# A four-layer mixer, expert and attention kernel: intermediates kept in PSUM, small VectorE operations in other forms, all queues laid out anew, loads reordered

## The chip, the cores and the metric

One Trainium2 chip, all 8 cores. Each core runs the same program on its own two of 16 sequences; no core talks to another. The metric is the device time in microseconds of the slowest core, as the median over runs. The profile is of one execution, on its slowest core.

## The reference, cut to what matters

Each sequence has 256 rows of 128 numbers, x. Six steps follow one another, each of which reads the layer-normalised rows n(x) and adds its result to x:

```
layer 0   x += experts16(n(x))        # top 2 of 16 experts, inner width 88, softmax gates
layer 1   x += mixer(n(x))            # state-space block with a causal convolution of 4 taps
layer 2   x += experts16(n(x))        # same weights as layer 0
layer 3   x += experts8(n(x))         # top 2 of 8 experts of width 256, sigmoid gates, and a shared one
layer 4   x += attention(n(x))        # 16 heads of 8 numbers, rotary positions, slopes, causal
layer 5   x += experts8(n(x))         # same weights as layer 3

experts16:  p = softmax(n Wg'); the two largest, made to sum to 1
            out = sum_e gate_e * (silu(n W1[e]) * (n W3[e])) W2[e]
mixer:      dt = softplus(n Wdt');  A_t = -exp(A_log) dt
            xBC = prelu(conv(n Win')) ; Y = state-space scan of xBC in blocks with decays exp(cumsum A_t)
            out = layernorm(gelu(n Win2') * Y) W3'
attention:  q, k rotated (x1 cos - x2 sin, x1 sin + x2 cos); softmax(q k' + slope * distance) v
```

All products are wanted in float32 accuracy. The kernel gets it from float16 pairs: a high part and a low part (the number minus its high part), three products for one.

## The kernel before, in words

Rows lie on the 128 partitions, two tiles of 128 rows for each of the two sequences q = 0, 1. The order of stages is BOUNDS: experts of layer 0 for q = 0, then 1; mixer for 0, 1; experts of layer 2; experts of layer 3; attention; experts of layer 5. Each stage begins with *rows*: VectorE takes mean and variance (L953, L959, L962), GpSimd the power -0.5 (rstd, L619), VectorE the shift (L976), ScalarE normalises (xn, L770), TensorE transposes (L1284), ScalarE and VectorE cut high and low part (L777, L982).

An expert *step* is two tiles of 128 inner columns. TensorE makes gate and up products (L1324) into two PSUM banks; ScalarE applies silu (L793, or tanh in the steps listed in BY_TANH, with VectorE's L1042 and L1052 completing it); VectorE multiplies (L1053; in layers 0 and 2 also by the spread gates, L1072); ScalarE cuts the high part (hhi, L802), GpSimd the low one (hlo, L652); TensorE multiplies down (L1377). In layers 3 and 5 VectorE adds each expert with its gate to x (L1101); in layers 0 and 2 PSUM collects all and the gates are spread by a product with a 0/1 matrix (L1359). A stage of layers 0 and 2 has 6 steps, one of layers 3 and 5 nine.

The *routing* (L985 to L1032) is a chain of small VectorE instructions: the two largest logits, their places, comparisons with a table of expert numbers (experts), a power on GpSimd (L626), a reciprocal, products. In layers 0 and 2 GpSimd then makes the gates and cuts them in three bfloat16 parts with seven linked instructions (L640 to L645), and TensorE transposes these (L1314).

The *mixer* of a sequence goes through a ring of three PSUM banks in the order of MIX_ORDER: step sizes (dt), the two convolution products (bc, xc), cumulative sums (cum), g, decays (seg0, seg1), u2, yd, yoff, and the last transposes and product. A use of a bank may begin when the use three places earlier has been released (ring_wait). The softplus is an exponential and a logarithm on ScalarE (L808, L810), each with a table load. The four taps of the convolution weights are formed ahead by TensorE (L1399).

The *attention* of a sequence goes through two double banks (PAIR_ORDER), released in the same manner: projection, rotary products (L1212), their sum (L1220), high part (L856), low part (L1223), spreading over 32-row groups (L1506, L1512), first scores with maxima by VectorE (L1233), a transpose of the maxima (L1194 to L1197, L1522 to L1527), second scores, exponentials (L882, L884), low parts (L706 on GpSimd, L1244 on VectorE), weighted sums (L1596).

Every engine works through one queue in order. That order is written by hand as a table AT of due times, one list for each kind of work; interleave() merges the generators of an engine by these numbers, and nothing else of them reaches the chip. Semaphores alone order work between engines. On VectorE, `ch.link` issues an instruction and lets the pipe drain before the next.

Loads are issued on SP's queue (L563 to L579) and three on ScalarE's. The weights of layers 3 and 5 are converted in nine pieces of 768 columns during the mixer (L732, L733 on ScalarE, L612 on GpSimd).

## Time and profile before

| | |
|---|---|
| median of 3 runs | 273.72 us (273.48 to 274.91) |
| the profiled execution | 273.04 us |
| its span on the slowest core, first to last instruction | 271.3 us |
| spans of the eight cores | 268.5 to 271.3 us |
| mean granted TensorE clock of the cores | 0.924 to 0.949 |
| busy: TensorE, VectorE, ScalarE, GpSimd | 222.8, 184.7, 156.7, 134.1 us |
| HBM read | 11.62 MB, nearly all in the first 41 us |

The busy time of an engine is the union of its instructions; the rest of the span it waits or issues. The granted clock is 1.00 at 2.4 GHz and 0.50 at 1.2 GHz.

### The profile page before, as it was taken

The numbers are of one execution on the slowest core, as the hardware profiler recorded it, in microseconds if no ns is written. First come the engines' busy times: TensorE is split into PE (matmuls) and PEld (weight loads), VectorE is DVE, ScalarE is ACT, GpSimd is POOL, SyncE is SP. The second block draws the span as 40 slices with busy tenths as digits, with TensorE's granted clock in tenths as the row PEclk, the third lists the DMA queues.
The fourth block names the chain that finished last, engine by engine and source line by source line (L and its number), as shares of the span: only waits on it lengthen the run. The fifth ranks groups of instructions, "written<-read, shape, count | busy, mean of one in ns | idle before, by whom it ended". The sixth has DMA issues, their size and how long they took to land. (4 is left out here: it accounts for less than half of the span.)

```text
span 271.3 us, 6321 instructions; the slowest of 8 cores (268.5 to 271.3 us)
## 1 busy us (share of the span) xinstructions
PE 222.8 (82%) x2398; PEld 172.7 (64%) x2398; DVE 184.7 (68%) x492; ACT 156.7 (58%) x265; POOL 134.1 (49%) x152
## 2 busy tenths in 40 slices
PE   0468997997398979789999899889968857999893
PEld 0246774966275759568897697466634536898782
DVE  2477748598557767677767778871783896468663
ACT  3346987988246644265665462778224576465450
POOL 2233587748814346555756542366012382356553
PEclk9999999999677979999999999995795995799999
DMA  5999970000000004000000000000000000000000
GB/s 143 295 237 288 347 254 4 0 2 0 1 2 0 0 2 155 4 0 4 0 2 2 1 2 0 2 2 0 2 1 2 4 1 2 0 2 2 21 2 19
DMA packets 7022, 12.29 MB, mean 45 GB/s; under 512 B 2256, under 2 KB 5072, under 8 KB 6480
## 3 DMA queue, kind: packets, MB, share of 16 engines
q1 hardware_dynamic: 6560, 11.00, 13.3%
q10 hardware_dynamic: 432, 0.88, 1.3%
q8 instruction: 19, 0.31, 0.5%
q14 instruction: 11, 0.09, 0.1%
HBM read 11.62 MB, written 0.26 MB: 44 GB/s over the span
## 5 line engine op out<-in xcount | busy, mean ns | idle before, releaser
L652 POOL TENSOR_TENSOR work_mem<-work_mem 128x512 f16<-128x512 f32 (+1 forms) x60 | 68.1, 1136 | 61.7 <-ACT work_mem L802 61.6
L802 ACT ACTIVATE work_mem<-work_mem 128x512 f16<-128x512 f32 (+1 forms) x60 | 36.7, 612 | 33.8 <-DVE work_mem L1053 19.2
L793 ACT ACTIVATE work_mem<-set 128x512 f32<-128x512 f32 (+1 forms) x60 | 34.6, 577 | 24.3 <-PE set L1324 19.7
L1053 DVE TENSOR_TENSOR work_mem<-work_mem,set 128x512 f32<-128x512 f32 (+1 forms) x53 | 35.5, 669 | 16.7 <-PE set L1324 15.1
L1377 PE MATMUL bO<-w2F1hi,work_mem 128*128 128x128 f16 x288 | 28.3, 222 | 2.5 <-DVE x L1101 2.4
L706 POOL TENSOR_TENSOR seq_mem<-work_mem,seq_mem 128x1024 f16<-128x1024 f32 x8 | 17.2, 2148 | 18.1 <-ACT seq_mem L884 18.1
L1101 DVE SCALAR_TENSOR_TENSOR x<-bO,rgate,x 128x128 f32<-128x128 f32 x64 | 19.3, 344 | 6.5 <-PE bO L1377 6.4
L1377 PEld LDWEIGHTS bO<-w2F1hi,work_mem 128*128 128x128 f16 x288 | 20.0, 99 | 4.2 <-DVE x L1101 3.3
L619 POOL TENSOR_TENSOR rstd<-vpe,neghalf 128x2 f32<-128x2 f32 x12 | 8.9, 740 | 27.9 <-DVE vpe L962 27.8
L1072 DVE TENSOR_TENSOR work_mem<-work_mem,set 128x512 f32<-128x512 f32 (+1 forms) x24 | 15.4, 641 | 5.5 <-PE set L1359 4.8
L1377 PE MATMUL bO<-w2F0hi,work_mem 128*128 128x128 f16 x176 | 16.9, 219 | 1.9 <-POOL work_mem L652 1.4
L1233 DVE TENSOR_REDUCE stage_mem<-set 128x8 f32<-128x1024 f32 x12 | 14.5, 1220 | 5.3 <-PE set L1491 5.2
L1324 PE MATMUL set<-xhi,w1gF1hi 128*128 128x256 f16 x72 | 14.7, 288 | 3.7 <-DVE work_mem L1042 3.6
L882 ACT ACTIVATE work_mem<-set 128x1024 f32<-128x1024 f32 x12 | 12.3, 1027 | 8.2 <-PE set L1491 8.2
L770 ACT ACTIVATE xn<-x,shift,rstd 128x128 f32<-128x128 f32 x24 | 10.5, 485 | 11.0 <-DVE shift L976 10.8
L1324 PE MATMUL set<-xhi,w1uF1hi 128*128 128x256 f16 x72 | 14.6, 287 | 1.8 <-DVE work_mem L1053 1.8
L1324 PE MATMUL set<-xhi,w1gF1lo 128*128 128x256 f16 x72 | 14.7, 288 | 0.0
L1324 PE MATMUL set<-xlo,w1gF1hi 128*128 128x256 f16 x72 | 14.5, 285 | 0.0
L1324 PE MATMUL set<-xlo,w1uF1hi 128*128 128x256 f16 x72 | 14.5, 285 | 0.0
L1324 PE MATMUL set<-xhi,w1uF1lo 128*128 128x256 f16 x72 | 14.5, 285 | 0.0
L1377 PEld LDWEIGHTS bO<-w2F0hi,work_mem 128*128 128x128 f16 x176 | 12.2, 98 | 3.4 <-POOL work_mem L652 1.7
L1284 PE MATMUL bT<-ident,xn 128*128 128x128 f32 x20 | 4.7, 322 | 11.6 <-ACT xn L770 11.6
(258 smaller groups left out, 586.9 us busy)
## 6 DMA issues: line engine op xcount, KB each, us to landing
conv_mem<-convw_dram SPq DMA_DIRECT2D x1, 2304.0 KB, 11.5
stage_mem<-w1g_dram SPq DMA_DIRECT2D x1, 1152.0 KB, 10.0
stage_mem<-w1u_dram SPq DMA_DIRECT2D x1, 1152.0 KB, 12.3
stage_mem<-w_dram SPq DMA_DIRECT2D x1, 1152.0 KB, 14.9
conv_mem<-spreadm_dram SPq DMA_DIRECT2D x1, 512.0 KB, 3.6
stage_mem<-w1g_dram SPq DMA_DIRECT2D x1, 448.0 KB, 8.8
stage_mem<-w1u_dram SPq DMA_DIRECT2D x1, 448.0 KB, 9.6
stage_mem<-w_dram SPq DMA_DIRECT2D x1, 448.0 KB, 6.4
```

Source lines behind the costliest of these rows:

```text
L652: pool.tensor_tensor(ehh[1][:, g % HHDEEP, 0:w], eh[:, g % HDEEP, 0:w], ehh[0][:, g % HHDEEP, 0:w], ALU.subtract)\
L706: pool.tensor_tensor(plo[:, n % PRING, :], pt[:, n % PTRING, :], phi[:, n % PRING, :], ALU.subtract).then_inc(S["plo_pool"], 1)
L770: ins = act.activation(xn[:, t, :], x[:, t, :], ACT.Identity, scale=rstd[:, t:t + 1], bias=shift[:, t:t + 1])
L793: act.activation(eact[:, g % 2, 0:st.width], gate_bank[:, 0:st.width], func, scale=scale).then_inc(S["e_act_ready"], 1)
L802: act.activation(ehh[0][:, g % HHDEEP, 0:w], eh[:, g % HDEEP, 0:w], ACT.Copy).then_inc(S["e_hhi_ready"], 1)
L882: act.activation(pt[:, n % PTRING, :], src, ACT.Exp, scale=AD ** -0.5)
L1053: return dve.tensor_tensor(dst, act_of(g), up, ALU.mult)
L1072: dve.tensor_tensor(dst, act_of(g), spread_gates[:, 0:st.width], ALU.mult).then_inc(S["e_h_ready"], 1)
L1101: ins = dve.scalar_tensor_tensor(row, down_half[:, t * P:(t + 1) * P], rgate[:, st.stage, t, e:e + 1], row, ALU.mult, ALU.add)
L1233: dve.tensor_reduce(dst, pair_of(q, name)[:, :].rearrange("p (h k) -> p h k", k=P), AX, ALU.max, negate=True)\
L1324: ins = nc.tensor.matmul(dst[:, half * SEQ:(half + 1) * SEQ], W[name, st.kind][p][:, t * P:(t + 1) * P], xs[r][:, tok], start=n == 0 and h ...
L1377: ins = nc.tensor.matmul(down_half[:, t * P:(t + 1) * P], ehh[p][:, g % HHDEEP, half * SEQ + t * P:half * SEQ + (t + 1) * P], W["w2", st.k ...
```

## The change

1. *VectorE's small instructions.* Shift, logits limit, power inputs, conversions of the indices, comparisons with the expert numbers, gate weights: `tensor_tensor` and multi-column `tensor_scalar` or `tensor_copy` between SBUF tensors become reductions over a last axis of one or two, or `tensor_scalar` with columns of one element as scalars. Expert numbers lie in a table of three rows with a spare column each; comparison and weight are one instruction. Epsilon, one and the logits' limit lie as constants beside the numbers that they are reduced with. The gates of layers 0 and 2 are finished by VectorE; GpSimd keeps four of its seven instructions there.
2. *Intermediates in PSUM.* The biased convolution outputs, the softplus and its sum, the decays, the state-space sum and the rotated queries and keys are written back into their bank and read there; the bank is released by the last of these readers. yoff and yd change places in the ring.
3. *Functions.* The exponential of the softplus and that of A_log are powers on GpSimd.
4. *Order.* The whole table AT is replaced; first4 comes before second0 in PAIR_ORDER; BY_TANH is a fixed list.
5. *Loads.* The router weights of layers 0 and 2 come second, the second sequence's rows fourth, the convolution weights (with a semaphore of their own) ahead of the small mixer loads, the router weights of layers 3 and 5 after them; expert numbers, the small identity and the last piece of w2 move to ScalarE's queue. Five more small memsets.

```diff
-        MIX_ORDER = ["dt", "bc", "xc", "cum", "g", "seg0", "seg1", "u2", "yd", "yoff", "hnT", "my"]
-        PAIR_ORDER = ["project", "spread0", "spread1", "first0", "first1", "first2", "max0", "first3", "second0", "first4", "first5",
+        MIX_ORDER = ["dt", "bc", "xc", "cum", "g", "seg0", "seg1", "u2", "yoff", "yd", "hnT", "my"]
+        PAIR_ORDER = ["project", "spread0", "spread1", "first0", "first1", "first2", "max0", "first3", "first4", "second0", "first5",
...
-        BY_TANH = [g for g in range(len(STEPS)) if any(a <= AT["act"][g] <= z for a, z in TANH_TIMES)]
+        BY_TANH = [10, 11, 42, 43, 44, 45, 46]
...
             sp.dma_start(x[:, 0:ST, :], x_dram[:, 0]).then_inc(x_loaded[0], 16)
+            load(sp, "wr0", wr["F0"], wr0_loaded)
             load(sp, "ident", ident, ident_loaded)
-            load(sp, "wr0", wr["F0"], wr0_loaded)
+            sp.dma_start(x[:, ST:2 * ST, :], x_dram[:, 1]).then_inc(x_loaded[1], 16)
             load_first(sp, "w1g", 1)
-            sp.dma_start(x[:, ST:2 * ST, :], x_dram[:, 1]).then_inc(x_loaded[1], 16)
             load_first(sp, "w1u", 1)
             load_first(sp, "w2", 0)
-            for n, dst in ROUTER:
-                load(sp, n, dst, router_loaded)
-            load_first(sp, "w2", 1)
+            load(sp, "convw", convw, conv_loaded)
+            load(sp, "win1", win1, conv_loaded)
             for n, dst in MIXER_LOADS:
                 load(sp, n, dst, mixer_loaded)
+            for n, dst in LATE_ROUTER:
+                load(sp, n, dst, late_router_loaded)
...
-                    for k in range(2):
-                        chain(pool.tensor_tensor(eq[:, k, :, :], eq[:, k, :, :], fgw[:, q, :, k:k + 1].broadcast_to([P, ST, E0]), ALU.mult))
-                    chain(pool.tensor_tensor(gate[:, :, :], eq[:, 0, :, :], eq[:, 1, :, :], ALU.add))
-                    chain(pool.tensor_copy(part[0], gate[:, :, :]))
+                    chain(pool.tensor_copy(part[0], gate[:, q]))
...
+            def step_powers(q):
+                yield AT["mpow"][q]
+                t = slice(q * ST, (q + 1) * ST)
+                pool.wait_ge(S["dtc_ready"], q + 1)
+                pool.tensor_tensor(de[:, t, :], euler[:, 0:1, 0:1].broadcast_to([P, ST, HEADS]), dtc[:, t, :], ALU.pow).then_inc(S["e_ready"], 1)
...
+            load_first(act, "w2", 1)
...
-                act.activation(de[:, t, :], dtc[:, t, :], ACT.Exp).then_inc(S["e_ready"], 1)
...
-                act.activation(sp_[:, t, :], de[:, t, :], ACT.Ln, bias=1.0).then_inc(S["sp_ready"], 1)
+                act.activation(dt_part(q, 1), de[:, t, :], ACT.Ln, bias=1.0).then_inc(S["sp_ready"], 1)
...
-                    act.activation(decay[q][:, t, :], ring_of((f"seg{t}", q))[:, :], ACT.Exp, scale=-1.0).then_inc(ring_sem((f"seg{t}", q)), 1)
+                    bank = ring_of((f"seg{t}", q))
+                    act.activation(bank, bank, ACT.Exp, scale=-1.0).then_inc(S["decay_ready"], 1)
...
-                    dve.scalar_tensor_tensor(shift[:, t], mv[:, t, 0], -1.0, rstd[:, t], ALU.mult, ALU.mult).then_inc(S["r_shift_ready"], 1)
+                    for t in seq_tiles(q):
+                        ins = dve.tensor_scalar(shift[:, t:t + 1], mv[:, t, 0:1], rstd[:, t:t + 1], -1.0, ALU.mult, ALU.mult)
...
-                    ch.link(dve.tensor_scalar(rgw[:, :, :], rpout[:, :, :], 2.0 * WSCALE ** 2, 2.0 * WSCALE ** 2, ALU.mult, ALU.add))
-                    ch.link(dve.reciprocal(rgw[:, :, :], rgw[:, :, :]))
-                    for n in range(2):
-                        ch.add(dve.tensor_tensor(req[:, n, :, :], req[:, n, :, :], rgw[:, :, n:n + 1].broadcast_to([P, ST, E1]), ALU.mult))
...
+                        ch.link(dve.tensor_reduce(rgw[:, :, :], rpout[:, :, :, :], AX, ALU.add))
+                        ch.link(dve.reciprocal(rgw[:, :, :], rgw[:, :, :]))
+                        for t in range(ST):
+                            for n in range(2):
+                                ch.add(dve.tensor_scalar(rgw[:, t, n:n + 1], rgw[:, t, n:n + 1], 0.5 / WSCALE ** 2, None, ALU.mult))
+                        ch.join()
...
+                            ch.add(dve.tensor_scalar(req[:, t, 0:3 * k, n].rearrange("p (r k) -> p r k", r=3), table, rtopf[:, t, n:n + 1], rgw[:, t, n:n + 1],
+                                                     ALU.is_equal, ALU.mult))
...
-                dve.tensor_tensor(qk[:, :, :], rope[:, :, 0, :], rope[:, :, 1, :], ALU.add).then_inc(S["qk_summed"], 1)
+                dve.tensor_tensor(src[:, :, 0, :], src[:, :, 0, :], rope[:, :, :], ALU.add).then_inc(S["qk_summed"], 1)
...
-                dve.tensor_tensor(qks[q][:, :, 1, :], qk[:, :, :], qks[q][:, :, 0, :], ALU.subtract).then_inc(S["part_lo"], 1)
+                dve.tensor_tensor(qks[q][:, :, 1, :], src[:, :, 0, :], qks[q][:, :, 0, :], ALU.subtract).then_inc(pair_sem(q, "project"), 1)
```

The due times (here those of the row transposes, stage by stage) change like this:

```diff
-            "T": [7.3, 19.59, 42.07, 70.18, 78.02, 100.42, 110.5, 133.09, 147.62, 180.11, 195.87, 230.07],
+            "T": [8.71, 11.13, 40.89, 65.53, 71.77, 91.77, 102.06, 120.51, 137.19, 165.51, 185.9, 215.09],
```

## Rows read from the trace of the kernel before

**Rows 1.** the page (busy us, share; granted clock in slices); TensorE's first row:

```profile
PE 222.8 (82%) x2398; PEld 172.7 (64%) x2398; DVE 184.7 (68%) x492; ACT 156.7 (58%) x265; POOL 134.1 (49%) x152
PEclk9999999999677979999999999995795995799999
```

**Rows 2.** busy time by stretch (start:end, length, engines, clock): the low-clock stretches:

```profile
70.50:77.30 6.80, 4.76 (x26) 3.75 (x27) 3.42 (x7) 1.74 (x4) 2.87 (x3) 0.50 0.00 1
224.10:234.30 10.20, 9.07 (x112) 7.39 (x113) 5.86 (x13) 5.81 (x8) 2.40 (x3) 0.50 0.01 2
sum 41.00, PE 36.60 PEld 25.16 DVE 19.18 ACT 20.81 POOL 15.44; mean PE 6.10 PEld 4.19 DVE 3.20 ACT 3.47 POOL 2.57
```

**Rows 3.** timeline of PE (start, duration, work, [idle before]): the head, and stops at crossings:

```profile
8.70 0.66 PE L1284 MATMUL bT<-ident,xn 128*128 128x128 f32 x2 [8.70 <-ACT xn L770]
13.03 0.61 PE L1324 MATMUL set<-xlo,w1gF0hi 128*128 128x256 f16 x2 [1.96 <-DVE xlo L982]
66.50 0.40 PE L1377 MATMUL bO<-w2F0hi,work_mem 128*128 128x128 f16 x4 [1.01 <-POOL work_mem L652]
82.39 0.36 PE L1429 MATMUL set<-dd,later 128*128 128x4 f32 x2 [1.54 <-DVE dd L1120]
114.58 0.29 PE L1314 MATMUL bT<-identb,gparts 128*128 128x128 bf16 x2 [1.20 <-POOL gparts L645]
220.21 0.75 PE L1596 MATMUL bT<-va,seq_mem 128*128 128x9 f16 x24 [0.97 <-DVE seq_mem L1244]
```

**Rows 4.** timeline of PE: stops behind VectorE's small instructions:

```profile
44.75 0.39 PE L1359 MATMUL set<-gT,sel 128*128 128x256 bf16 x2 [1.10 <-DVE work_mem L1072]
73.63 0.69 PE L1284 MATMUL bT<-ident,xn 128*128 128x128 f32 x2 [1.25 <-ACT xn L770]
225.23 0.61 PE L1324 MATMUL set<-xhi,w1gF1hi 128*128 128x256 f16 x2 [3.49 <-DVE work_mem L1042]
254.10 0.39 PE L1324 MATMUL set<-xhi,w1uF1hi 128*128 128x256 f16 x2 [0.95 <-DVE work_mem L1053]
```

**Rows 5.** timeline of DVE: small instructions that took long:

```profile
71.21 1.45 DVE L976 SCALAR_TENSOR_TENSOR shift<-mv,rstd 128x2 f32<-128x2 f32 x1
220.32 1.76 DVE L1027 TENSOR_SCALAR rgw<-rpout 128x4 f32<-128x4 f32 x1
```

**Rows 6.** timeline of POOL: what ran at 71 us:

```profile
71.01 1.64 POOL L612 TENSOR_TENSOR w2F1lo<-stage_mem,w2F1hi 128x768 f16<-128x768 f32 x1
```

**Rows 7.** timeline of DVE: the start, and two small instructions in a row:

```profile
11.47 0.49 DVE L953 BATCH_NORM_STATS2 stats<-x 128x6 f32<-128x128 f32 x2 [3.22 <-DMA x<-x_dram]
16.54 0.16 DVE L1023 TENSOR_SCALAR fgw<-rpout 128x2 f32<-128x2 f32 x1
16.79 0.17 DVE L1024 RECIPROCAL fgw<-fgw 128x2 f32<-128x2 f32 x1
```

**Rows 8.** groups by line and shape (count, total us, mean ns, idle): tables and powers:

```profile
L810 ACT ACT_TABLE_LOAD x2 | 2.6, 1283 | 0.0
L810 ACT ACTIVATE sp_<-de 128x8 f32<-128x8 f32 x2 | 0.4, 208 | 0.0
L626 POOL TENSOR_TENSOR rpout<-euler,rpin 128x4 f32<-128x4 f32 x4 | 4.0, 1008 | 0.3
L626 POOL TENSOR_TENSOR rpout<-euler,rpin 128x2 f32<-128x2 f32 x4 | 2.8, 700 | 4.0 <-DVE rpin L1004 4.0
```

**Rows 9.** timeline of POOL: the first two of the seven gate instructions:

```profile
17.29 0.24 POOL L640 TENSOR_TENSOR feq<-feq,fgw 128x32 f32<-128x32 f32 x1 [1.84 <-DVE fgw L1025]
17.69 0.24 POOL L640 TENSOR_TENSOR feq<-feq,fgw 128x32 f32<-128x32 f32 x1 [0.16 <-issue]
```

**Rows 10.** groups by line and shape: VectorE with operands in SBUF, ScalarE's copy:

```profile
L1137 DVE TENSOR_SCALAR seq_mem<-work_mem,slope 128x512 f32<-128x512 f32 x2 | 1.5, 772 | 0.0
L1223 DVE TENSOR_TENSOR stage_mem<-work_mem,stage_mem 128x512 f16<-128x512 f32 x2 | 1.4, 688 | 0.1
L856 ACT ACTIVATE stage_mem<-work_mem 128x512 f16<-128x512 f32 x2 | 1.3, 630 | 3.8 <-DVE work_mem L1220 3.8
```

More of the change, by code:

```diff
@@ L38 @@
 SATURATED = 16.635532
+EXPERT_ROW = {"F0": 6, "F1": 4}
+EXPERT_TABLE = {kind: 3 * (k + 1) for kind, k in EXPERT_ROW.items()}
 FILL_START = 1
@@ L468, in build @@
-            "mixed": [191.19, 224.62],
-            "add": [191.99, 225.63],
+            "whi": [4.7, 7.0, 11.5, 14.5, 15.5, 16.18],
+            "wlo": [5.9, 8.32, 13.07, 16.92, 18.87, 24.19],
+            "rhi": [7.54],
+            "rlo": [8.93],
+            "mixhi": [28.0],
+            "mixlo": [29.6],
+            "tap": [24.71, 26.92, 29.35, 31.34],
+            "taphi": [26.92, 29.25, 31.56, 34.0],
+            "taplo": [27.51, 31.2, 32.08, 34.77],
+            "rate": [32.32],
+            "latehi": [38.0, 42.56, 45.41, 48.26, 51.6, 55.03, 59.12, 60.74, 62.36],
@@ new lines, in build @@
+            "hstats": [60.19, 82.17],
+            "hrstd": [62.34, 83.36],
+            "hn": [63.68, 84.49],
+            "hnT": [64.46, 85.27],
+            "hnTc": [65.58, 86.4],
+            "my": [66.21, 87.03],
+            "madd": [67.33, 88.15],
+            "bias": [137.15, 166.32],
+            "project": [139.42, 171.3],
+            "values": [143.15, 169.23],
+            "vcopy": [143.71, 172.99],
+            "vlo": [144.66, 174.05],
+            "rope": [140.96, 172.84],
+            "sum": [142.3, 174.55],
@@ L528, in wait_gate_bank @@
                 eng.wait_ge(S["e_act_ready"], g)
-        FILLS = 6 + 2 * NSEQ
+        FILLS = 11 + 2 * NSEQ
         scratch = sb("scratch", [P, 1])
@@ L717, in _ @@
             load(act, "sel0", sel, sel_loaded)
+            for n, dst in ROUTER:
+                load(act, n, dst, router_loaded)
+            load_first(act, "w2", 1)
             act.wait_ge(zeroed, FILLS)
@@ L875, in probabilities @@
                         wait_plo(act, n - PTRING)
-                        if n >= PRING:
+                        if n >= PRING and n not in DVE_PHI:
                             act.wait_ge(S["pv_done"], n - PRING + 1)
@@ new lines, in routing @@
+                    k = EXPERT_ROW[kind]
+                    at = 0 if kind == "F0" else EXPERT_TABLE["F0"]
+                    table = experts[:, at:at + EXPERT_TABLE[kind]].rearrange("p (r k) -> p r k", r=3)[:, :, 0:k]
+                    for t in range(ST):
+                        for n in range(2):
+                            ch.add(dve.tensor_scalar(req[:, t, 0:3 * k, n].rearrange("p (r k) -> p r k", r=3), table, rtopf[:, t, n:n + 1], rgw[:, t, n:n + 1],
+                                                     ALU.is_equal, ALU.mult))
@@ L1452, in mixer @@
                     if name == "yd":
-                        pe.wait_ge(S["xs_val"], q + 1)
-                        pe.wait_ge(S["mt_ready"], ST * (q + 1))
+                        for other in ("xc", "seg0", "seg1"):
+                            ring_wait(pe, (other, q), 1)
                         for t in range(ST):
@@ L1690 @@
     arrays["identb"] = np.eye(P).astype(bf)
-    arrays["experts"] = np.broadcast_to(np.arange(E0, dtype=np.float32), (P, NT, E0))
+    arrays["experts"] = np.broadcast_to(np.concatenate([(k * r + np.arange(k + 1)) for k in EXPERT_ROW.values() for r in range(3)]).astype(np.float32),
+                                        (P, sum(EXPERT_TABLE.values())))
     for name, e, i in (("sel0", E0, I0),):
```

387 lines of the change are left out of this document (193 added, 194 removed), and 62 rows, old and new, of the table AT.

## The prediction

> **What bounds the kernel now.** I read the page first, then the stretches by clock, then the timelines of TensorE and VectorE around each stop. TensorE is busy 222.8 us of the span of 271.3 us and no other engine over 184.7 us [rows 1], so the time is TensorE's work plus what TensorE waits for: 48.5 us. 8.7 us of that is the head, in which the first rows are loaded and normalised [rows 3]; it stays, and so does a short tail. The second thing in the page is its granted clock: it dips near slices 11 to 15 and 29 to 34 [rows 1]. By stretch, the clock is at the lower of its two levels (1.2 instead of 2.4 GHz, shown as 0.50) for 41.0 us, and TensorE is busy 36.6 us of that [rows 2]. Work that TensorE alone limits takes twice as long there. One of these stretches begins at 224.1 us, inside a stop of 3.49 us that ends at 225.23 [rows 2, 4]; another at 70.5, around the stop of 1.25 us that ends at 73.63 [rows 2, 4].
>
> The stops have three kinds. First, seven of them, from 0.68 to 3.49 us and 9.2 us together, stand behind small VectorE instructions that took far longer than their size; the first, the two longest and the last are [rows 4]. An L976 on 128x2 numbers took 1.45 us, an L1027 on 128x4 took 1.76 us [rows 5], where like-sized ones take 0.16 [rows 7]. At 71.21 the reason can be seen: GpSimd had begun a 1.64 us subtraction at 71.01 that ends at 72.65, and the L976 that began at 71.21 ends at 72.66 [rows 5, 6]. The small instruction waited for GpSimd's to end. Second, stops with one cause: 1.96 us at 13.03, 1.54 us at 82.39, 1.20 us at 114.58 [rows 3]. Third, six stops (first 1.01 us at 66.50, last 0.97 at 220.21, 6.1 us in sum) where a stage runs out while the next is late, which is a matter of order [rows 3].
>
> **The change, part by part.** The sum is made against the profiled execution's own time, 273.0 us (span 271.3 and 1.8 around it); the median of the runs is 273.7, 0.7 above it.
>
> *Small VectorE instructions in other forms, and intermediates in PSUM.* The instructions that waited (two SBUF tensors, or one whose elements are many) become reductions, one-element scalar forms, or tables with three rows, and the larger products read their ring bank. If they no longer wait, all seven stops close: +9.2 us. Bounds: 0 if the new forms wait too; 9.2 plus later consequences. The row nearest to the new forms is the reciprocal L1024, 0.17 us, on few elements beside GpSimd work elsewhere [rows 7]; I take 9.2.
> What they cost: there are 44 more VectorE instructions (12 in the shifts, 5 in each of four routings of 16 experts, 3 in each of four of 8). Two linked small ones stand 0.25 us apart, 16.54 to 16.79 [rows 7]; unlinked ones go closer. After the power, a routing of 8 experts grows by two linked steps, 0.5 us, four times 2.0 us; other expert steps stand ready on TensorE for half of it: 1.0 us lost. Bounds 0 and 2.0.
> The larger ones: a scalar form on 128x512 from SBUF takes 0.77 us, a two-tensor form 0.69 [rows 10], so nothing measured is lost by a bank as source; I take 0. The Trainium skill, page "VectorE: DVE Perf Modes", section "Why PSUM operands drop a tier", says that a PSUM operand shuts an instruction out of the mode that takes one tensor through both ports. By that rule the four scalar forms that move to a bank would lose some 0.35 us each, 1.4 us in all; the 0.77 us of the same form in SBUF does not show the faster mode.
>
> *Banks held longer.* The bank of the rotated queries and keys is now held until the low part is cut off, so the second spread waits for ScalarE's copy (0.63) and the subtraction (0.69) [rows 10]: 1.3 us later, per sequence. In the first, expert steps lie beside it; in the second, few do: 1.0 us lost (bounds 0 and 2.6). The state-space banks are released by an instruction that TensorE's next use needed anyway: 0.
>
> *Loads.* VectorE's queue stands 3.22 us on the second sequence's rows, with the first's low part behind it, and TensorE's stop of 1.96 us at 13.03 is that [rows 3, 7]. The second rows now go ahead of every large load of SP's queue: +2.0 us. The other cover is weights: the second gate chunk comes 128 KB later. Bounds 0 and 2.8. The convolution weights come before the small mixer loads, and the late router weights last; the former are what the tap products need, and other work hides the rest. Two tables move to ScalarE's queue, whose conversions wait for loads anyway. Five more small memsets end before the first rows land: 0.
>
> *Step sizes.* The exponential leaves ScalarE for a power on GpSimd. Before, a table load and the exponential, then a table load and the logarithm, 1.28 and 0.21 each: 2.98 us [rows 8]. Powers take 0.70 us on two columns and 1.01 on four [rows 8], so 0.155 us more a column and an estimated 1.63 on eight; then the logarithm, 0.21, if its table is loaded meanwhile: 1.84, or 3.12 if not. Taken: +1.1 us out of the stop of 1.54 at 82.39 [rows 3]; bounds -0.1 and +1.5. The rate's exponential saves two table loads, hidden.
>
> *Gate parts.* Three of GpSimd's seven instructions go, 0.40 us from start to start (17.29 to 17.69) [rows 9]: 1.2 us; VectorE takes up three steps more behind the power, about 0.8 us. Net 0.4 us at each of two stops, that of 1.20 at 114.58 and its like behind 17.29 [rows 3, 9]: +0.8; bounds -0.5 and +2.4.
>
> *Order.* All queues are laid out anew. Mixer, second expert stage and attention overlap more; the third kind of stop, 6.1 us, is what it can close. Two thirds: +4.0 us. Bounds -6 (an order that fits other durations: as many new stops as it closes) and +8 (idle of TensorE under 0.3 us too).
>
> *Clock.* Without the stop of 3.49 us I expect the low stretch of 224.1 to 234.3 gone: 9.07 us of busy time there would take half, +4.5 us [rows 2]. Bounds 0 and +9 (the stretch at 70.5 and one more, 4.76 us busy in the former).
>
> Sum: 9.2 - 1.0 - 1.0 + 2.0 + 1.1 + 0.8 + 4.0 + 4.5 = 19.6 us. 273.0 - 19.6 = 253.4 for the profiled execution, 254.1 for the median.
>
> **The rivals.**
> (a) The waits go, the clock does not follow. Three of the low stretches lie in the attention of the second sequence, where TensorE is thinly used; the change moves no work of TensorE there. Then 4.5 us stay, and the order gives 1 us only: 254.1 + 4.5 + 3 = 261.6. Against it: the page's dip at 224 begins with a stop that has a named cause.
> (b) The gain is larger: attention and second expert stage close up, the low stretch at 70.5 goes too (half of 4.76, 2.4 us) and idle crumbs give another 4: 247.7. For it: besides the head and the stops named, 20 us of idle are left (48.5 - 8.7 - 9.2 - 6.1 - 2.0 - 1.5 - 1.2). Against: 70.5 lies where one sequence's mixer ends and the next begins, a chain of dependent steps through four engines.
> (c) The waits for GpSimd only move: the large forms still there (low parts of probabilities, normalisation of the mixer) and GpSimd's own hold. Half the 9.2 us stays, and with it the clock: 254.1 + 4.6 + 4.5 + 4 = 267.2.
> (d) Slower: the order is out of step with the durations. Every queue is served in order, so a VectorE routing that ends late holds the gate sum behind it, and then TensorE, as at 225.23. If each of the four 8-expert routings and both attention parts opens a stop of 3.5 us (21 us), and three of these bring a low stretch like that of 224.1 (4.5 us each, 13.5), the 34.5 us outweigh the 19.6: 254.1 + 34.5 - 8.5 (order and clock terms counted already) = 280.1. It decides from about four such stops on. The Trainium skill, same page, section "Rules for kernel authors", speaks for it: keep the number of chained VectorE instructions small, since each one drains. The rows say that a step costs 0.25 us, too little unless the queue behind is tight.
>
> **How the numbers follow.** Chances: the forecast 0.47, (a) 0.20, (b) 0.16, (c) 0.10, (d) 0.05, no change 0.02. The predicted time is 254.1 us. The range takes in (b) below and (a) with 3 us of its order bound above: 247 to 265. What this measurement can tell from no change is about 0.5%, 1.4 us. Faster 0.93, same 0.02, slower 0.05.
>
> **What would show it.** L976's successor and the new routing rows at 0.15 to 0.2 us in every instance; no stop near 3.5 us behind the routing of the fifth layer; xlo of the first rows before 11 us; the step-size chain under 2 us; fewer than 35 us at the low clock; TensorE's idle near 35 us. I am wrong if small VectorE rows still reach 1 us, if the low clock still totals 40 us, or if new stops of over 1 us stand behind banks (second spread, taps, weights of the first stage).

## The result, and the profile after

The changed kernel takes 262.25 us (median; the kernel before 274.05 in the same comparison), a ratio of 0.9625 with a 95% interval of 0.9583 to 0.9667. It is faster by 3.8%, some 10.3 us. Some executions of every kernel run a few per cent longer at a lower clock, and the ratios, here and below, are of the executions free of that, so they can differ from the quotient of the medians. The forecast was 254.1 us, 19.6 less than before; the time lies inside the range, and rival (a) with 261.6 came nearest. So the question of this section and the next two is where the other 9.3 us of the sum went.

The page of the changed kernel (busy us, share of the span of 261.0; granted clock in 40 slices), against [rows 1]:

```profile
PE 219.3 (84%) x2398; PEld 171.9 (66%) x2398; DVE 178.6 (68%) x536; ACT 150.8 (58%) x258; POOL 134.4 (52%) x148
PEclk9997799999968999999999999997579599999999
```

Both profiled executions show core 6, so they can be put side by side. The span fell by 10.3 us, from 271.3 to 261.0. TensorE's busy time fell by 3.5, from 222.8 to 219.3, with the same 2398 matmuls: that is the clock. Its idle time fell by 6.8, from 48.5 to 41.7: the head (all that lies ahead of the first matmul) grew by 4.4, and all later stops together shrank by 11.2.

VectorE's small instructions, by line and shape (count, total us, mean ns, idle); then VectorE's timeline (start, duration) at the routing of the fifth layer:

```profile
L992 DVE TENSOR_SCALAR shift<-mv,rstd 128x1 f32<-128x1 f32 x24 | 4.0, 207 | 2.2 <-POOL rstd L628 2.1
L1065 DVE TENSOR_SCALAR req<-experts,rtopf,rgw 128x12 f32<-128x12 f32 x16 | 3.5, 280 | 0.4
```

```profile
220.34 0.15 DVE L1054 TENSOR_REDUCE rgw<-rpout 128x4 f32<-128x8 f32 x1
220.85 0.34 DVE L1058 TENSOR_SCALAR rgw<-rgw 128x1 f32<-128x1 f32 x4
221.28 0.87 DVE L1065 TENSOR_SCALAR req<-experts,rtopf,rgw 128x12 f32<-128x12 f32 x4
222.24 0.19 DVE L1069 TENSOR_REDUCE rgate<-req 128x16 f32<-128x32 f32 x1
```

The waits of [rows 5] are gone: the 24 instructions of the shift have a mean of 207 ns, and the sum that took 1.76 us takes 0.15. Counted over all of VectorE, the time above the shortest instance of each line and shape was 19.3 us before and is 3.6 after. The stop of 3.49 us of [rows 4] is gone too.

TensorE's timeline at the two places that got worse (first the second of them before, then both in the changed kernel), and VectorE's at the first of them:

```profile
20.22 0.27 PE L1314 MATMUL bT<-identb,gparts 128*128 128x128 bf16 x2 [1.50 <-issue]
```

```profile
13.05 0.66 PE L1330 MATMUL bT<-ident,xn 128*128 128x128 f32 x2 [13.05 <-ACT xn L787]
24.06 0.37 PE L1360 MATMUL bT<-identb,gparts 128*128 128x128 bf16 x2 [3.37 <-issue]
```

```profile
10.68 0.49 DVE L969 BATCH_NORM_STATS2 stats<-x 128x6 f32<-128x128 f32 x2 [3.90 <-DMA x<-x_dram]
11.67 0.33 DVE L992 TENSOR_SCALAR shift<-mv,rstd 128x1 f32<-128x1 f32 x2
```

The first transpose comes at 13.05 us, before at 8.70 [rows 3]. VectorE stands 3.90 us on the second sequence's rows, and now the shift of the *first* sequence (11.67) stands behind them; before, the shift had gone ahead and only the low part waited. The stop of 1.96 us for that low part [rows 3] is gone: from 13.05 to 20.7 TensorE stands idle for 0.19 us. Then the gates' transpose waits 3.37 us, where it waited 1.50 before.

Busy time by stretch, for two of the five stretches at the lower clock and their sum, against [rows 2]:

```profile
22.40:29.20 6.80, 4.58 (x28) 3.06 (x29) 4.26 (x10) 2.42 (x5) 2.63 (x5) 0.50 0.79 178
179.40:189.60 10.20, 9.79 (x116) 6.28 (x117) 2.86 (x5) 7.97 (x11) 5.71 (x4) 0.50 0.01 2
sum 34.00, PE 30.42 PEld 20.04 DVE 14.12 ACT 15.94 POOL 13.69; mean PE 6.08 PEld 4.01 DVE 2.82 ACT 3.19 POOL 2.74
```

The stretch at 224 is gone; a new one begins at 22.4, inside the longer stop. In all 34.0 us at the lower clock instead of 41.0. That is this core: on core 0 the mean granted clock fell, from 0.949 to 0.940, and its span still fell from 268.5 to 258.5 us. So the gain of the whole does not hang on the clock.

The start times of a few landmarks, read from the timelines, show where the time comes from (us; in brackets the stretch since the landmark before). Step n is ScalarE's activation of expert step n; "rows A" are the transposes of the rows of the first sequence's attention.

| kernel | first matmul | step 6 | step 24 | rows A | step 42 | end |
|---|---|---|---|---|---|---|
| before | 8.7 | 40.8 (32.1) | 125.1 (84.3) | 153.3 (28.2) | 208.2 (54.9) | 271.3 (63.1) |
| after | 13.1 | 45.5 (32.4) | 123.1 (77.6) | 151.6 (28.5) | 207.4 (55.8) | 261.0 (53.6) |

The mixer with the second expert stage brings 6.7 us (84.3 to 77.6). Behind that the table follows the first sequence: expert steps 40 and 41 run at 158.6 and 160.4, 8.4 and 9.1 us earlier than before, but step 42, the first behind the first sequence's attention, only 0.9 us. The kernel ends with the second sequence. TensorE's transposes of the second sequence's rows, for its attention and for its last stage, before and then after:

```profile
185.94 0.69 PE L1284 MATMUL set<-ident,xn 128*128 128x128 f32 x2
243.41 0.40 PE L1284 MATMUL bT<-ident,xn 128*128 128x128 f32 x2
```

```profile
179.46 0.69 PE L1330 MATMUL set<-ident,xn 128*128 128x128 f32 x2 [1.28 <-ACT xn L787]
234.88 0.44 PE L1330 MATMUL bT<-ident,xn 128*128 128x128 f32 x2 [0.30 <-ACT xn L787]
```

They come 6.5 and 8.5 us earlier. So the lead is not lost in the attention: the new order runs the second sequence's expert steps earlier, beside the first one's attention, whose own next rows come 1.2 us later than before (202.97 and 201.82). From step 24 on, the second sequence gains 4.4 us up to its attention, 2.1 in it and 1.8 behind it.

### The profile page after: what moved, and what is told of

It reads as the page before. It is cut to its first block, busy times and chain, and to the rows that moved or that the text cites. A ratio compares the mean times of both kernels' runs of the same rounds, so it can differ in the third digit from the quotient of the medians.

```text
span 261.0 us, 6356 instructions; the slowest of 8 cores (257.2 to 261.0 us)
## 1 busy us (share of the span) xinstructions
PE 219.3 (84%) x2398; PEld 171.9 (66%) x2398; DVE 178.6 (68%) x536; ACT 150.8 (58%) x258; POOL 134.4 (52%) x148
## 4 chain that ended last, share of the span: by engine, by line
PE 49%; DVE 22%; ACT 10%; issue 9%; DMA 3%; DVEq 3%; POOL 2%; SPq 1%; ACTq 0%; POOLq 0%
PE set L1370 20%; PE bO L1423 10%; DVE stage_mem L1270 4%; DVE work_mem L1090 3%; DMA x<-x_dram 3%; PE set L1445 3%; DVEq L918 2%; PE set L1316 2%; PE set L1558 2%; DVE x L1138 2%; PE set L1533 2%; PE set L1405 1%; PE set L1482 1%; PE set L1537 1%; ACT work_mem L810 1%
## 5 line engine op out<-in xcount | busy, mean ns | idle before, releaser
L1423 PE MATMUL bO<-w2F1hi,work_mem 128*128 128x128 f16 x288 | 27.9, 219 | 1.5 <-DVE x L1138 1.4
L1138 DVE SCALAR_TENSOR_TENSOR x<-bO,rgate,x 128x128 f32<-128x128 f32 x64 | 19.3, 344 | 2.5 <-PE bO L1423 2.2
L1370 PE MATMUL set<-xhi,w1gF1hi 128*128 128x256 f16 x72 | 14.0, 277 | 0.1
L1370 PE MATMUL set<-xhi,w1gF1lo 128*128 128x256 f16 x72 | 14.0, 277 | 0.0
L1423 PE MATMUL bO<-w2F1lo,work_mem 128*128 128x128 f16 x144 | 13.9, 219 | 0.0
```

The costliest lines, as they stand in the source:

```text
L1138: ins = dve.scalar_tensor_tensor(row, down_half[:, t * P:(t + 1) * P], rgate[:, st.stage, t, e:e + 1], row, ALU.mult, ALU.add)
L1370: ins = nc.tensor.matmul(dst[:, half * SEQ:(half + 1) * SEQ], W[name, st.kind][p][:, t * P:(t + 1) * P], xs[r][:, tok], start=n == 0 and h ...
L1423: ins = nc.tensor.matmul(down_half[:, t * P:(t + 1) * P], ehh[p][:, g % HHDEEP, half * SEQ + t * P:half * SEQ + (t + 1) * P], W["w2", st.k ...
```

## The experiments

Ratios are against the kernel before, run on the same chip in the same rounds; its medians there were 274.8 to 276.8 us. Kernels of different rounds are compared by these ratios; 1% is some 2.7 us.

**The two halves of the change, one without the other.** The changed kernel with the old forms:

```diff
-    dve.tensor_reduce(plus_eps[:, cols], out[:, cols, 1:3], AX, ALU.add)
+    dve.tensor_scalar(plus_eps[:, cols], out[:, cols, 1], EPS, None, ALU.add)
   (and shifts, routing, the gates' products on GpSimd, the maxima's parts)
```

> The changed kernel (its order, loads and PSUM intermediates) with the small VectorE work in the old forms: variances, shifts, routing, the gates' products on GpSimd, the maxima's parts. Theory A: the waits for GpSimd are the gain: the excess of small instructions over their shortest is back at some 10 us or more, five or more of them over 1 us, and the time is 270 to 276. Theory B: the new order avoids most collisions anyway, or the 44 added instructions give back what the waits cost: 262 to 266.

279.28 us, ratio 1.0204 (1.0134 to 1.0275): slower than the kernel before. It is theory A, and more than it said (270 to 276). VectorE's timeline, GpSimd's and TensorE's in that kernel:

```profile
230.40 2.08 DVE L1047 TENSOR_TENSOR req<-req,rgw 128x16 f32<-128x16 f32 x2
232.56 1.93 DVE L1049 TENSOR_TENSOR rgate<-req 128x16 f32<-128x16 f32 x1
```

```profile
230.23 4.24 POOL L726 TENSOR_TENSOR seq_mem<-work_mem,seq_mem 128x1024 f16<-128x1024 f32 x2 [2.96 <-PE bT L1622]
```

```profile
235.90 0.28 PE L1350 MATMUL set<-xhi,w1uF1hi 128*128 128x256 f16 x1 [2.65 <-DVE work_mem L1069]
```

Two products on 16 numbers take 2.08 us and the sum behind them 1.93, both beside GpSimd's two subtractions that run from 230.2 to 234.5; the second of these ends where the sum does. TensorE stands 2.65 us behind them, and a stretch at the lower clock (236.4 to 243.3) begins right behind this stop. The time above the shortest instances is 24.2 us there.

The small forms alone, on the kernel before:

```diff
-    dve.scalar_tensor_tensor(shift[:, t], mv[:, t, 0], -1.0, rstd[:, t], ALU.mult, ALU.mult)
+    for t in seq_tiles(q): dve.tensor_scalar(shift[:, t:t + 1], mv[:, t, 0:1], rstd[:, t:t + 1], -1.0, ALU.mult, ALU.mult)
   (and the other small forms; order, loads and buffers of before)
```

> The kernel before with the small VectorE work (variances, shifts, routing, the gates' products taken from GpSimd, the maxima's parts) in the new forms, and nothing else changed: order, loads and buffers of before. Theory A (the waits for GpSimd lay on the path, as the prediction's sum has it): 9 us and the low stretch at 224 go, 262 to 266. Theory B (the order of before is where the time stays: in the old order, with all else of the change, nothing was gained although the waits had gone): 270 to 275, the waits gone from the small instructions (excess under 5 us), and the added chained steps stand in their place. The old forms in the new order gave 279.3; if both halves alone give nothing and both together 11, the gain is a product of the two.

268.4 us, ratio 0.9749 (0.9685 to 0.9814): between the theories. The waits are nearly gone (5.3 us above the shortest instances, against 19.3), and the forms bring 2.5%, some 7 us. The stop at the fifth layer's routing is 1.98 us, not 0. It ends with L1064, which VectorE begins at 222.28, right behind the last step of the routing chain, so what is left is the chain itself:

```profile
223.01 0.51 PE L1346 MATMUL set<-xhi,w1gF1hi 128*128 128x256 f16 x2 [1.98 <-DVE work_mem L1064]
```

Everything but the order:

```diff
-        AT, MIX_ORDER, PAIR_ORDER, BY_TANH of the change
+        those of before (the new GpSimd powers placed beside their old neighbours)
```

> The changed kernel (new forms, PSUM intermediates, new loads) with the old table of times, the old bank orders and the old list of steps made by tanh, so all queues are in the order from before. Theory A (the forms bring the gain, the new order little or nothing): 260 to 263 us. Theory B (the order brings its 4 us, as forecast): 266 to 268. Theory C (the new order costs, since it takes filler from the second sequence's attention and puts the first shift behind a load): 255 to 259. In the traces: length of the attention stretch between the 42nd expert step and the last of the first expert stage's, 38.8 us before and 47 after.

274.89 us, ratio 1.0019 (0.9973 to 1.0064): no gain at all. With all else in place the order is worth 3.9%, more than even theory B had it. The forms are worth 5.8% in the changed kernel (1.0204 to 0.9625) and 2.5% on the kernel before. The parts don't add up. One reason is shown: the new order packs small VectorE work beside GpSimd's large instructions, where the old forms wait (24.2 us against 19.3). The two kernels differ in banks and loads too, and no run has the new order on the kernel before, so the comparison is not of forms and order alone. What the runs do say: all of the change beside the forms is worth 1.2% on top of them (0.9749 to 0.9625), and 2.7% of the order's 3.9 make good what the rest costs in the old order (1.0019 against 0.9749).

**The projection's bank.** In the old order something beside the forms costs 2.7% (1.0019 against 0.9749). The kernel of the run just told, with the rotated queries and keys in SBUF:

```diff
-    dst = src[:, :, 0, :] if k == 0 else rope[:, :, :]      # rotated in the bank, held until the low part
+    dst = rope[:, :, k, :]                                  # bank free after the second product
```

> The changed kernel in the old order (274.9 us, ratio 1.002), with the rotated queries and keys in SBUF again. The small forms alone, on the kernel before, gave a ratio of 0.975; so intermediates in PSUM and the loads cost some 7 us in the old order. Theory A: it is the projection's bank, held until the low part is cut off: from the rotation to the copied keys it took 8.3 us in the old order with the bank against 5.3 us with SBUF in the forms-alone run; back in SBUF: 271 to 272, ratio 0.985 to 0.99. Theory B: it is the loads and the state-space banks, or where the conversions of the late weights wait for their load; no change, 274 to 275.

270.43 us, ratio 0.9889 (0.9855 to 0.9923): theory A, 1.3% of the 2.7. VectorE's timeline of the second sequence, rotation and copied keys, first with the bank, then with SBUF:

```profile
193.84 0.69 DVE L1227 SCALAR_TENSOR_TENSOR stage_mem<-set,ropes 128x512 f32<-128x512 f32 x1 [3.54 <-PE set L1290]
202.12 1.23 DVE L1237 CAST qka<-set 128x1024 f16<-128x1024 f32 x1 [0.65 <-PE set L1532]
```

```profile
192.54 0.69 DVE L1227 SCALAR_TENSOR_TENSOR stage_mem<-set,ropec 128x512 f32<-128x512 f32 x1 [3.54 <-PE set L1294]
...
197.84 1.23 DVE L1241 CAST qka<-set 128x1024 f16<-128x1024 f32 x1
```

From the start of the first row to the start of the second it is 8.3 us against 5.3. The other 1.4% was not taken apart.

The same edit in the new order:

> The changed kernel with the rotated queries and keys in SBUF again: the projection's bank is released by the second product of the rotation, not by the low part. Theory: holding the bank costs the second spread some 1.3 us per sequence, and since the attention of the second sequence is a chain with little work of TensorE beside it, the time falls by 1 us, to 261. Rival: the spread's bank is freed by another wait anyway (the last probabilities), no difference within 0.5 us.

264.15 us, ratio 0.9602 (0.9546 to 0.9658), by ratio no different from the changed kernel's 0.9625; the rival. From the second sequence's rows to its last rows' transposes it is 55.0 us against 55.4. In both kernels VectorE stands over 3 us on that spread (3.05 and 3.21): in the new order TensorE's queue has the first sequence's weighted sums ahead of it anyway. A held bank costs some 3.6 us in one order and nothing that shows in the other.

**The head and the loads.** The second sequence's statistics behind the first low part:

```diff
-    "stats": [4.9, 6.51, ...   "shift": [7.51, 9.01, ...
+    "stats": [4.9, 9.66, ...   "shift": [7.51, 9.75, ...
```

> The changed kernel with one change: the second sequence's first statistics (and its power, shift and scaling) are placed behind the first sequence's low part, instead of ahead of its shift. In the changed kernel VectorE stands 3.90 us on the second rows' load, with the first shift behind it, and TensorE's first matmul comes at 13.05 us (before the change 8.70). Theory: it is this place in VectorE's queue; the first matmul comes at 9 to 10 us and, if the lead lives, the time falls by 2.5 to 4 us (262.2 to about 259), and the low-clock stretch at 22.4 to 29.2 goes or shrinks. Rival 1: the lead is eaten by the gates' chain and the weight chunks before 47 us: head at 9.5, time within 1 us of 262.2. Rival 2: the first rows too come late by the loads beside them: head not under 12 us.

261.34 us, ratio 0.9554 (0.9503 to 0.9605); the profiled span is 259.3, 1.7 less. The interval overlaps that of the changed kernel, so the gain is near the noise. TensorE's timeline:

```profile
8.76 0.66 PE L1330 MATMUL bT<-ident,xn 128*128 128x128 f32 x2 [8.76 <-DMA ident<-ident_dram]
21.09 0.37 PE L1360 MATMUL bT<-identb,gparts 128*128 128x128 bf16 x2 [3.37 <-issue]
```

The head is back at 8.76, 4.3 us earlier, but the gates' transpose comes only 3.0 us earlier, behind two new stops of 0.95 and 0.90 us, with its own stop of 3.37 us as long as ever, and step 6 only 1.9 us earlier. The theory on the place in the queue holds, that on the gain only by half. The low stretch stays (20.3 to 27.2). In this profile the granted clock is also 0.81 for 15.1 us on cores 0 to 3 (here from 38.4) and for 4.3 us on cores 4 to 7, which it is nowhere in the changed kernel's profile; some of the missing gain may be that.

The old loads, in the changed kernel:

> The changed kernel with the loads in the old order and on the old queues (identity, router, gate chunk, second rows, ...; experts' table, bf16 identity and the last chunk of W2 back on SyncE's queue; convolution weights among the mixer's). Theory: the new load order gave nothing; the second rows landed at 10.68 instead of 11.47 in spite of an issue half a us earlier, and nobody gained by it: with old loads the time is 262 to 264 (the head moves from 13.05 to about 13.8). Rival: the three loads on ScalarE's queue go beside the first rows and slow them and the first weight chunks: with old loads the first rows land earlier and the time is 259 to 261.

265.41 us, ratio 0.9697 (0.9647 to 0.9746), 4.1 us over the run just told and some 2 over the changed kernel, whose interval its own touches. The theory had 262 to 264, with the head at 13.8, where it is. The new loads are worth about 2 us, a little more than the theory said; what of it is not the head (0.7 us) was not traced.

The first routing ahead of the second statistics:

> The changed kernel; at its start VectorE takes the first routing ahead of the second sequence's statistics and shift, and GpSimd the gate parts early; TensorE's transposes of the second rows come a little later. In the run with the statistics moved behind the first low part alone, the head fell from 13.05 to 8.8 us, but half of the gain was given back by a stop of 3.37 us ahead of the gates' transpose, since the first logits stood behind the second shift. Theory: that stop shrinks under 2 us and the time is 1 to 2.5 us below 261.3 (that run). Rival: the stop stays, since TensorE has run out of weight chunks by then anyway: 261 to 262.

261.22 us, ratio 0.9505 (0.9448 to 0.9562), against 0.9554 without it: the intervals overlap, and the profiled spans (259.2 and 259.3) are the same. So the rival, as far as it can be told: in place of the stop of 3.37 us there are one of 3.25 us, ending at 17.00 behind an expert product, and one of 1.53 at the gates' copy.

**The late weights' conversions.**

```diff
-    "latehi": [32.0, 34.55, 36.25, ...   "latelo": [36.01, 37.78, ...
+    "latehi": [38.0, 42.56, 45.41, ...   "latelo": [39.62, 46.32, ...
```

> The small forms alone, on the kernel before (268.4 us, ratio 0.975), with one piece of the new order: the conversions of the late expert weights (both parts) are placed where the new table has them, 6 us and more later. In the forms-alone run ScalarE's queue stood 2.3 us on the load of these weights (it landed at 38.0), with the gates' copy and the expert steps behind it; step 6 came at 43.9 instead of 40.8. The same load took 7.7 to 13.8 us from issue to landing in the profiles so far. Theory: a good part of what the new order brings is that nothing urgent stands behind this load; step 6 comes 2 to 3 us earlier and the time is 265 to 266.5, ratio 0.965 to 0.97. Rival: the lead is lost in the mixer, whose steps wait for each other; within 1 us of 268.4.

277.4 us, ratio 1.0098 (1.0042 to 1.0155): 3.5% slower than the forms alone, and the theory fell. TensorE's timeline in the mixer, of a core that took 278.6 us where the other seven took 269.0 to 273.3:

```profile
65.14 1.19 PE L1437 MATMUL set<-conv_mem 64*128 64x256 f32 x2 [2.60 <-DVE conv_mem L1124]
85.54 1.08 PE L1465 MATMUL set<-ident,seq_mem 128*128 128x128 f32 x4 [4.43 <-DVE seq_mem L1169]
```

Put later in the old order, the conversions fall into the mixer's chain: its stop ahead of the transposes grows from 2.84 us to 4.43, and one of 2.60 comes up. The same two stops stand on cores 0 and 3. From step 6 to step 24 those cores take 88.0 and 87.9 us, and with the forms alone no core takes over 83.9. This piece of the new order gains nothing when it is carried over alone.

**The attention.** The second projection ahead of the first sequence's last score tile:

> The changed kernel with the second sequence's query and key projection put ahead of the first sequence's last score tile (bank order and all queues), and its spreads, scores, probabilities and sums some 3 us earlier in the queues. Theory: from the rows at 147.8 us to 224 the time is set by the chain of the attention and not by TensorE's work; what the expert steps gained (9 us at step 41) was lost because the second projection waits behind the first sequence's tiles (rows ready at 182.9, projection at 185.6 to 188.3, spreads' low part at 195). With it earlier by 3 to 5 us the time falls by 3 to 4 us, to 258 to 259. Rival: the chain is bound by ScalarE's exponentials or by filler steps; the time stays within 1 us of 262.2, or rises.

271.35 us, ratio 0.9856 (0.9794 to 0.9919), 2.3% or some 6 us slower than the change; the rival, and worse. Measured from the second rows' transposes, the second sequence's first scores come some 2.9 us earlier, but its normalisation does not (47.4 us behind the transposes, 47.2 in the changed kernel), and step 47 comes at 232.8 instead of 226.8. So starting this chain earlier in this way does not end it earlier.

42 matmuls more, whose result nobody reads, just ahead of TensorE's waits in the attention (on the kernel with the head mended):

```diff
+    for _ in range(count):       # at ten places, 1 to 9 each
+        nc.tensor.matmul(gate_bank[:, 0:256], wqks[:, 0, 0:P], wqks[:, 0, 0:256], start=True, stop=True)
```

> The run with the statistics moved (261.3 us), and 42 matmuls of 128x256 more, whose result nobody reads (some 4.6 us at the full clock), put into TensorE's queue just ahead of its waits in the attention stretch, 168 to 200 us. There TensorE is at the lower clock for 20 us (177 to 188, 191 to 194, 201 to 208). Theory: the clock falls since TensorE stands idle in the 5 us before (busy 2.9 of 5 us from 175 to 180), and work at the lower clock is what the chain waits for; with the idle filled one or more of the low stretches go and the time falls by 1 to 5 us. Rival: the stretches stay, or the chain is set by the other engines, and the added work only costs: 261.5 to 266.

256.89 us, ratio 0.9400 (0.9347 to 0.9452): 1.6% faster than without them (0.9554), by doing more. Busy time by stretch (each kernel's slowest core) without them, then with them:

```profile
175.00:180.00 5.00, 2.89 (x70) 2.29 (x72) 1.23 (x8) 4.17 (x7) 3.50 (x4) 0.73 0.01 3
180.00:185.00 5.00, 4.76 (x54) 2.72 (x54) 1.42 (x2) 4.47 (x6) 3.04 (x2) 0.50 0.00 0
185.00:190.00 5.00, 3.63 (x61) 2.94 (x59) 3.09 (x6) 2.05 (x4) 1.18 (x1) 0.74 0.02 3
```

```profile
175.00:180.00 5.00, 4.04 (x67) 2.44 (x64) 1.63 (x4) 4.29 (x8) 3.36 (x3) 1.00 0.01 3
180.00:185.00 5.00, 4.11 (x51) 2.90 (x52) 0.32 (x1) 4.71 (x6) 4.14 (x2) 0.77 0.01 3
185.00:190.00 5.00, 4.15 (x92) 3.56 (x89) 4.16 (x8) 0.60 (x1) 0.06 (x1) 0.89 0.00 0
```

Without them TensorE is busy 2.89 of the 5 us from 175 and the clock falls at 177; with them 4.04 us, and the clock falls only at 182.7, for 3.4 us. From the second sequence's rows to step 42 it is 25.6 us against 27.9. From the same rows to that sequence's last rows, the median of the eight cores is 51.4 us against 55.0, which is most of the gain. Some 0.8 us lie ahead of step 6, where this edit changes nothing; the run without them had its granted clock of 0.81 there, this one had not.

The same at the gates' transpose and at the mixer's (24 and 32 more, and 14 more in the attention):

> The run with 42 unread matmuls (256.9 us, ratio 0.940), carried further: 24 more ahead of the first gates' transpose (where TensorE stood 3.37 us, from 18.4, with a low stretch from 22), 32 more ahead of the first transposes of the mixer's output and of the next rows (3.00 us, from 67.3, with a low stretch from 70), and 14 more in the attention. Theory: each of these two stretches has an idle of some 3 us just before it, as the attention's had; filled, the low clock totals under 10 us and the time falls by a further 2 to 4 us, to 253 to 255. Rival 1: behind these two stops other engines set the pace (the mixer's chain), so the clock rises and the time does not: 256.5 to 257.5. Rival 2: where the stop is shorter on some core the added matmuls delay the chain itself: 257.5 to 260.

254.2 us, ratio 0.9227 (0.9179 to 0.9275). The page's clock, and TensorE's timeline at the two new places:

```profile
PEclk9999999999997999999999999999999799999999
```

```profile
17.04 2.78 PE L1666 MATMUL set<-xhi 128*128 128x256 f16 x24
20.57 0.27 PE L1361 MATMUL bT<-identb,gparts 128*128 128x128 bf16 x2 [0.74 <-issue]
...
65.21 3.00 PE L1668 MATMUL set<-wqks 128*128 128x256 f16 x26
```

The added 2.78 us stand where TensorE stood idle 3.37. What is left at 1.2 GHz is 3.7 to 8.2 us per core, the tail included (29.6 to 36.6 in the kernel with the head mended alone). It is 2.7 us faster than the run before it by the medians and 1.7% by the ratios; the theory said 2 to 4 us. Against that run, the median of the eight cores falls from 33.2 to 32.5 us between the first matmul and step 6, from 77.4 to 75.3 between steps 6 and 24, and from 51.4 to 49.8 between the second sequence's rows and its last rows. This version beats both kernels, the changed one by some 4%.

## Why the prediction was right and wrong

In runs, the forms with what the sum ascribes to them (9.2 - 1.0 + 0.8 + 4.5 = 13.5) measured 7, and the rest of the change on top of them (-1.0 + 2.0 + 1.1 + 4.0 = 6.1) measured 3.4. Of the signs that the prediction named, three came (small rows short, no stop of 3.5 us behind the routing, 34.0 us at the low clock) and three did not: xlo of the first rows comes at 14.16 us and not before 11, the step-size chain is not under 2 us, and TensorE's idle time is 41.7 us and not near 35.

*Waits of small instructions (+9.2).* Right in the trace: the rows are at 0.15 to 0.28 us, the stops of 1.10 and 3.49 at [rows 4] are gone, the others at 0.79 and 0.55. Mis-sized as a term on its own, as the 7 us for 13.5 say; in the changed kernel taking the forms back costs 16. The sum priced forms and order as if each kept its value without the other; that is the step that failed in its logic.

*More instructions (-1.0).* The chain behind the power is 2.1 us long (220.34 to the end of the reduction begun at 222.24), and in the old order a stop of 1.98 us stays on it. The term is there; its size was not told apart.

*Banks held (-1.0).* 0 in the new order, -3.6 in the old. The bounds (0 and -2.6) were too narrow on the far side. By the Trainium skill, page "VectorE: DVE Perf Modes", section "Why PSUM operands drop a tier", the prediction reckoned a further 1.4 us for the four scalar forms that read a bank, and did not take it. By line and shape in the changed kernel:

```profile
L1176 DVE TENSOR_SCALAR seq_mem<-set,slope 128x512 f32<-128x512 f32 x2 | 1.5, 746 | 0.0
L1162 DVE TENSOR_SCALAR conv_mem<-set,slope 128x256 f32<-128x256 f32 x2 | 1.0, 483 | 2.5 <-ACT set L831 2.5
L696 POOL TENSOR_TENSOR de<-euler,dtc 128x8 f32<-128x8 f32 x2 | 3.3, 1644 | 1.1 <-DVE dtc L1149 1.0
```

On 128x512 the bank costs nothing (746 ns, 772 from SBUF [rows 10]); on 128x256 it is 483 against 353 from SBUF, where the page's rule shows, 0.13 us each. That is some 0.3 us in all.

*Loads (+2.0).* Size of the loads right (about 2 us), place wrong: the second rows' load lands 0.8 us earlier, but the new order puts the first shift behind it, and the head is 4.4 us longer. The prediction looked at what stood behind the wait before, not at what the new table puts there, though the diff shows both. The stop of 1.96 us is gone, as forecast, but its wait now lies ahead of the first matmul. Against the sum the head is 4.4 of the 9.3 us missing on this core; 3.9 are idle time behind it and 1.0 is the clock. Its mending returned 1.7 to 2 us only; the rest was lost on the way to step 6.

*Step sizes (+1.1).* The power on eight columns takes 1.64 us, the 1.63 estimated. In the old order the term is what was forecast: from dt to dd the second sequence takes 3.1 us instead of 4.3, and the stop of 1.54 is 0.33. In the changed kernel the stop is gone, but not by this: the same chain takes 4.9 us (77.15 to 82.06), since ScalarE loads the table only at 79.93, 0.6 us behind the power's end. TensorE has convolution products to do until 82.4, the first of them at 1.2 GHz.

*Gate parts (+0.8).* The stop of 1.20 is gone, that at the start is longer (3.37 for 1.50): from the reduction behind the power to the last part it is 4.2 us against 3.6. VectorE's steps take 2.1 us instead of 0.7, GpSimd's 2.0 instead of 2.8, with a cast of 0.87 among them that takes 0.21 elsewhere. No run has this alone; the two stops together are no shorter.

*Order (+4.0).* All idle of TensorE behind the first matmul, where this term meets all the others but the clock, fell by 11.2 us; the sum had 15.1. The prediction's list of stops left out the second longest, at the end of the first sequence's mixer:

```profile
71.29 1.09 PE L1469 MATMUL set<-ident,seq_mem 128*128 128x128 f32 x4 [2.84 <-DVE seq_mem L1173]
```

It is this stop, and not that of 1.25 us behind it, in which the low stretch of 70.5 begins. In the changed kernel it is 3.00 us, ending at 72.67, and a stretch of 6.8 us at the low clock begins at 73.6. The order closed stops elsewhere (from 60 us to step 24 idle fell from 12.7 to 9.7 us, between the first and the second sequence's last rows from 6.4 to 1.1) and opened some in the first sequence's attention: from its rows to its next ones TensorE is idle 7.9 us instead of 5.2. How much of the missing 3.9 us belongs to this term alone stays open.

*Clock (+4.5).* The stretch at 224 went, as forecast; a new one came at 22 and those of the attention stayed. That is 3.5 us in TensorE's busy time on this core, and none on core 0, where it rose from 217.1 to 217.5. Rival (a) had said why the attention's would stay: TensorE is thinly used there. Its time was right within 0.7 us, but by luck: it kept the stretch at 224, which went, gave the order 1 us, and knew nothing of the head. Only the runs with added matmuls show what the clock was still worth: with 112 of them, 7 us by the medians (3.3% by the ratios) on top of the mended head.

The other rivals: (c) is out, the waits did not move (3.6 us above the shortest instances in all). (d)'s mechanism, a table out of step with durations, was seen in the mixed kernels: old order with new parts, 274.9; old forms in the new order, 279.3. (b) did not happen.

## What to carry to other kernels

A change of instruction forms and the order of the queues are one change: measure them together, and expect neither to keep its value alone. When a table of times moves an instruction that waits for a load, look at what the new table puts behind it. Where two sequences share the engines, follow the one that ends last: a landmark of the other can stand still while the time falls. Where a chain through four engines leaves TensorE thinly used, compare its granted clock there, and try unread matmuls just ahead of its waits; here that was worth some 7 us, and the whole change some 10.

## What the runs showed of the hardware

- TensorE stands idle or thinly used ahead of the low-clock stretches looked at here. In the changed kernel a stop of 3.37 us that ends at 24.06 holds the start of a 6.8 us stretch at 1.2 GHz, and one of 3.00 us that ends at 72.67 is followed by another at 73.6. In the kernel with the head mended, 2.89 busy us of the 5 from 175 come with the fall at 177. Not every stop is followed by one: those of 1.96 and 1.50 us in the first 21 us of the kernel before are not. With the idle filled by matmuls nobody reads, the clock stays at 2.4 GHz nearly throughout (mean granted clock 0.986 to 0.997 by core, against 0.922 to 0.943). The Trainium skill, page "TensorE: Matmul & The Clock Gate", section "Why this matters for your kernels", advises against idle gaps between bursts of matmuls; these runs agree with the advice.
- GpSimd can wait for VectorE too. A cast on 128x32 that takes 0.21 us took 0.87 once in the changed kernel, and ended with VectorE's 128x896 subtraction beside it:

```profile
22.38 1.11 DVE L929 SCALAR_TENSOR_TENSOR w1uF0lo<-stage_mem,w1uF0hi 128x896 f16<-128x896 f32 x1
```

```profile
22.69 0.87 POOL L652 CAST gparts<-gres 128x32 bf16<-128x32 f32 x1
```

- The first load of the late weights, 1152 KB, took 5.1 to 13.8 us from issue to landing in the profiles, whose kernels issue it at different times. Where ScalarE's conversion stands early in its queue, the expert steps behind it have to wait for that; how much of the time this costs was not measured.
